# Attention: when the zeros for the expert slots are written

**Profiler page.** The page is one execution under the profiler, slowest core; times in us unless marked ns, Lnnn a source line. Parts: engine busy times, 40 slices in busy tenths (PEclk is TensorE's granted clock), DMA queues, the critical chain, the costliest instruction groups (busy, mean ns, idle before and its releaser), DMA issues. The chain is left out here.

```text
span 3153.3 us, 37163 instructions
## 1 busy us (share of the span) xinstructions
PE 2301.9 (73%) x11073; PEld 1429.5 (45%) x11073; DVE 1956.2 (62%) x2492; ACT 1082.4 (34%) x1724; POOL 963.3 (31%) x549
## 2 busy tenths in 40 slices
PE   7999566666666666673599495788887699259992
PEld 3444222222222222262455374555655577149991
DVE  4777599999999999866100341777876521324443
ACT  3545233333323323231111110556665121036661
POOL 1111276666666666402100202000000021233345
PEclk9999889989989989986799797889988889679996
DMA  3443577667567667265300447654542511367776
GB/s 138 155 157 145 182 227 220 203 192 231 175 193 216 190 211 225 99 218 218 121 27 10 151 177 268 238 108 91 108 127 80 197 62 41 127 220 284 279 267 247
DMA packets 252372, 537.89 MB, mean 171 GB/s; under 512 B 20564, under 2 KB 83300, under 8 KB 251588
## 3 DMA queue, kind: packets, MB, share of 16 engines
q1 hardware_dynamic: 240084, 494.68, 48.4%
q0 software_dynamic: 12144, 41.43, 3.4%
HBM read 376.46 MB, written 159.57 MB: 170 GB/s over the span
## 5 line engine op out<-in xcount | busy, mean ns | idle before, releaser
L596 POOL TENSOR_TENSOR scan_inp<-scan_du,scan_b_bc 128x1024 f32<-128x1024 f32 x256 | 601.1, 2352 | 373.8 <-DVE scan_h L611 311.9
L611 DVE TENSOR_TENSOR_SCAN scan_h<-scan_decay,scan_inp 128x1024 f32<-128x1024 f32 x256 | 582.1, 2279 | 36.4 <-POOL scan_inp L596 36.0
L673 PE MATMUL scan_ps_y<-scan_hc,scan_ident 128*128 128x512 f32 x1024 | 513.7, 626 | 76.2 <-DVE scan_y L623 76.2
L582 ACT ACTIVATE scan_decay<-scan_delta,scan_a_cur 128x1024 f32<-128x1024 f32 x256 | 286.2, 1118 | 639.8 <-DVE scan_h L611 639.7
L655 PE MATMUL scan_ps_c<-scan_cs,scan_sel 96*128 96x512 bf16 x512 | 160.5, 396 | 269.3 <-DVE scan_hc L635 236.7
L635 DVE TENSOR_TENSOR scan_hc<-scan_h,scan_ps_c 128x1024 f32<-128x1024 f32 x256 | 306.1, 1196 | 46.6 <-PE scan_ps_c L655 46.6
L673 PEld LDWEIGHTS scan_ps_y<-scan_hc,scan_ident 128*128 128x128 f32 x1024 | 203.3, 200 | 256.6 <-issue 137.3
L655 PEld LDWEIGHTS scan_ps_c<-scan_cs,scan_sel 96*128 96x128 bf16 x512 | 34.3, 100 | 478.0 <-DVE scan_hc L635 421.9
L1417 ACT ACTIVATE att_p<-att_sm,att_low 128x128 f32<-128x128 f32 (+7 forms) x256 | 199.2, 778 | 128.9 <-DVE att_low L1455 126.0
L1455 DVE CUSTOM_DVE_ANT_0 att_sm<-att_ps_s,att_mask 128x128 f32<-128x128 f32 (+7 forms) x256 | 192.3, 751 | 58.4 <-PE att_ps_s L1356 58.2
L1369 PE MATMUL att_ps_t<-att_ident,att_p 128*128 128x128 f32 x1152 | 191.3, 289 | 49.7 <-DVE att_pT L1483 35.7
(11 more groups left out here) (286 smaller groups left out, 4467.6 us busy)
## 6 DMA issues: line engine op xcount, KB each, us to landing
scan_b_bc<-s_b SPq DMA_DIRECT2D x256, 512.0 KB, 10.6
att_q<-s_q SPq DMA_DIRECT2D x32, 512.0 KB, 13.2
att_kT<-s_k SPq DMA_DIRECT2D x32, 512.0 KB, 15.1
s_xs<-att_zeros POOLq DMA_DIRECT2D x31, 512.0 KB, 27.4
moe_xs<-s_xs SPq DMA_DIRECT2D x31, 512.0 KB, 5.6
moe_wgu<-in_wg SPq DMA_DIRECT2D x31, 512.0 KB, 4.3
moe_wgu<-in_wu SPq DMA_DIRECT2D x31, 512.0 KB, 5.1
moe_wd<-in_wd SPq DMA_DIRECT2D x31, 512.0 KB, 4.3
```

What stands on the lines that cost most here:

```text
L582: nc.scalar.activation(decay[:, n % RD, :], delta[:, b, :], ACT.Exp, scale=a_cur[:, b, n:n + 1]).then_inc(exp_ok, 1)
L596: nc.gpsimd.tensor_tensor(inp[:, n % R, :], du[:, b, :], b_bc[:, k, :], ALU.mult).then_inc(inp_ok, 1)
L611: nc.vector.tensor_tensor_scan(h[:, n % NH_, :], decay[:, n % RD, :], inp[:, n % R, :], 0.0, ALU.mult, ALU.add).then_inc(scan_ok, 1)
L673: last = nc.tensor.matmul(ps_y[:, half * 512:half * 512 + 512], ident[:, :], hc[:, n % R, half * 512:half * 512 + 512], start=(n == 0), st ...
```

**Timings so far.**

- time, median of 3 runs (lowest, highest): 3154.43 us (3152.57, 3164.01)
- the profiled execution: its own time / its span: 3155.07 us / 3153.3 us
- busy in the whole span: PE, DVE, ACT, POOL: 73%, 62%, 34%, 31%
- attention: first load issued / first and last score product start: 1941.9 / 1979.3 and 2411.3 us
- one load of q, k, v of a half group: 9 transfers of 512 KB
- mask, identity: 512 KB, 64 KB
- writes of zeros: 31 of 512 KB, median 27.4 us from issue to landing
- loads of the second group: first one set up: 2039.4 us

**Reference program.**

```python
qkv = jnp.einsum('bsd,od->bso', x, w_project)          # 16 heads of 32
att = jnp.einsum('bhqd,bhkd->bhqk', q, k) / math.sqrt(HEAD_DIM)
att = jnp.where(causal[None, None, :, :], jnp.float32(-1000000000.0), att)
att = jax.nn.softmax(att, axis=-1)
out = jnp.einsum('bhqk,bhkd->bhqd', att, v)
...
for e in range(E):                                      # 16 experts, two per token
    routed = routed + mask[..., e:e + 1] * _swiglu(x, wg[e], wu[e], wd[e])
```

**Change tried.** In the loop over the writes of zeros GpSimd first waits for `norm_ok`: write number i is issued when 2i + 1 blocks of queries are done. `s.hold` is such a wait, followed by an increment of a semaphore that nobody waits for. Nothing else differs.

```diff
             pool.wait_ge(z_ok, Z + 1)
             with pool.Fori(0, N_TILES * SLOT_TILE // Z_ROWS) as i:
+
+                s.hold(pool, norm_ok, Z + NORM + i * 2 + 1)
                 nc.gpsimd.dma_start(rows(a["s_xs"], i * Z_ROWS, Z_ROWS), zeros[:, :, :]).then_inc(z_out, 16)
             pool.wait_ge(z_out, N_TILES * SLOT_TILE // Z_ROWS * 16)
```

**Estimate beforehand.** TensorE's 45.4 us wait for the identity was taken to bound the head of attention. Landing near 1969 us instead of 1979 takes about 10 us off, nothing added for late writes: 3145 us, range 3136 to 3157 us.

**Effect.** Run time stayed within half a per cent, down by 0.35%.

The kernel with the change takes 3145.03 us, the median of 9 runs (3136.78 to 3147.79), against 3156.55 us for 9 runs of the kernel before (3152.57 to 3164.01). The ratio is 0.9965 with a 95% interval of 0.9956 to 0.9974: 0.35% faster, clear of noise and inside half a per cent.

A forecast was written before the change was run, and what follows sets the result against it.

The forecast's parts named there:

- the size of the gain at the head: Before TensorE's first score product: 5.3 MB alone at 214 GB/s take 25 us, identity lands near 1969 us, about 10 us gained.
- how the zeros cost their time: First 38 us of attention's loads: 16.3 MB of zeros share the full DMA engines with 5.3 MB needed, done in some 37 us.
- The head of attention: TensorE's 45.4 us wait before its first score product, ended by the identity, shrinks about 10 us without zeros beside the loads.
- The other term: Head of attention: some 2 us from the issue of the first loads to their first bytes, added to the 25 us.
- Late writes at no cost: Among the blocks of queries: 31 later writes, 2.5 us each at 214 GB/s, find DMA room; nothing on the path.
- The way to slower: In attention: GpSimd's 31 issues hold up VectorE, 26 us back against 10, giving 3170 us; slower by over 0.5%: 0.06.
- The rest of the kernel: Behind the first score product: no change counted; the forecast gain was only the 10 us at the head.

**Why the prediction was right, and where it missed.**

The measured time, 3145.03 us, is the forecast one, 3145 us, and the main cause is the one forecast. That the two agree so closely is in part luck: the gain was forecast at 10 us below a median of three runs (3154.43 us) and measured 11.5 us below one of nine (3156.55 us). The step that missed is the size of the gain at the head, and how the zeros cost their time was not what sharing by bytes would give.

**The head of attention.** The forecast was that TensorE's first wait, ended by the landing of the identity, shrinks since the zeros no longer share the DMA engines with the first loads. That is the main cause of the measured 11.5 us. The wait went from 45.4 to 33.8 us. With all writes issued at once after the first block of queries the first wait shrank nearly as much (to 34.5 us, and 3146.59 us for the kernel), so only their absence from the head counts; with 8 of the 31 writes put back to the head the wait was 38.5 us.

**Its size.** The step took the whole 5.3 MB of first loads at 214 GB/s, for a landing near 1969 us and a gain of 10 us. The first product started at 1967.42 us in place of 1979.30 us, 11.9 us earlier, 0.3 us of which is an earlier start of the stage. The rate was read from a stretch in which the same loads of a later group ran without zeros, and it fits the loads of q and k: 212 GB/s from 1943 to 1963 us. It does not fit the rest: from 1962 us on, with v, mask and identity, 1.54 MB moved in 5.4 us, 285 GB/s, which is some 2 us less than at 214 GB/s. The other term, 2 us from issue to the first bytes, was also too large: the first bytes moved about 1 us after the issue. From the first issue to the first product it was 25.8 us, where the sum had 27.

**How the zeros cost their time.** The prediction had all 16.3 MB of zeros sharing the engines with the first loads. In the trace of the kernel before, 7.65 MB of them had moved when the first product started; at the 411 GB/s of the full engines that would be 18.6 us, against 11.6 us measured. The cost does not follow the bytes. The loads of q and k, in packets of 4 KB, moved 2.55 MB beside the zeros from 1949 to 1962 us and 2.72 MB without them. The load of v behind them comes in packets of 512 bytes, and beside the zeros it got one packet for each of theirs (970 and 973 packets in 10 us, but 0.57 and 3.53 MB): 10 us for what takes 2.4 us alone. These 7.6 us are most of the 11.6. This is read from the traces; no run changed the packets of v.

**Why q and k lost so little.** With the zeros the full engines moved 297 and 411 GB/s; the loads of q and k alone filled them at 212 GB/s; the zeros with little beside them moved 358 to 376 GB/s where they ran in the feed-forward stage, and 415 GB/s behind the first block. A load of q or k writes 32 partitions, the zeros come from 128. The Trainium skill, on its page "SBUF — State Buffer", section "Door 1: The DMA port swizzle", says that a transfer on partitions 0 to 31 reaches 8 of 16 ports, some 218 GB/s, and one on 128 partitions all of them, 436 GB/s. The measured 212 GB/s lies near the first figure, and the 411 and 415 GB/s with zeros lie below the second; that the ports are the reason was not tried here.

**Late writes at no cost.** The step was to put nothing on the path for the 31 writes among the blocks of queries. It holds: with all writes moved out of attention into an earlier stage the kernel took 3145.99 us (ratio 0.9971, 0.9960 to 0.9982, against 0.9965 for the change), and with twice as many late writes 3144.79 us.

**The way to slower.** GpSimd's issues were to hold up VectorE for 0.8 us each, 26 us in all. They take 0.71 us each, and VectorE is busy for 348.62 us in attention against 348.60 us before; nothing of it shows.

**The rest of the kernel.** The forecast let it run as before. In the first pair of traces attention took 446.8 us from its first product to its last block in place of 442.9 us, with TensorE busy 2.9 us longer for the same matmuls at a granted clock of 0.92 in place of 0.93, and the stretch behind it, to the next stage's first store, 1.8 us less. The late writes are not the reason: without any of them attention took 446.3 us. A second trace of each kernel gave 444.0 us before and 446.7 us after. But over two traces of the kernel before and six in which the first product starts earlier, attention is 3.1 us longer and the stretch behind it 3.0 us shorter, on average; both together took 480.4 and 482.9 us before, 480.5 to 484.6 us in the six. So this step held in sum, to within the 1 or 2 us by which such traces scatter, and the two medians are 11.5 us apart, about what the head gave. Why time moves from attention to the stretch behind it stays open; the clock alone does not explain it, since with twice as many late writes attention took 446.7 us with TensorE busy for no longer than before (374.06 against 374.81 us).

**What to carry to other kernels.**

A transfer that nobody needs for long should not be issued beside the first loads of a stage, where an engine waits for the last of them; one wait on the stage's first result is enough, and spacing the writes out brought nothing more. Size the gain by the rates that the needed loads reach when they run alone, kind by kind, found in another stretch of the same trace, and not by the bytes taken away. What a transfer costs another depends on the packets of both: look first at the needed load with the smallest ones. And where time is lost in one stretch, look whether the next one gives it back, and take a second pair of traces, before a few microseconds in a kernel of 3 ms are given a cause.

**What the runs showed of the hardware.**

A full share of the DMA engines does not tell their rate: it was 1.02 at 212 GB/s with loads that write 32 partitions each, and 1.04 at 411 GB/s with zeros from 128 partitions beside the loads. Two queues with work got about the same number of packets, not of bytes: 970 of the loads and 973 of the zeros in 10 us, 0.57 and 3.53 MB. Sixteen megabytes at up to 415 GB/s, issued at once behind the first block, left no trace in TensorE's busy time beside them (17.4 and 18.5 us of 20, against 17.5 and 18.4 us).

The clock of TensorE falls at the turn from group to group, where TensorE stands for some 3.5 us (in the kernel before to 0.50 from 2093 to 2105 us, the lower of its two levels), and how long it stays low differs: the same half group, with the same instructions, took 63.03 and 62.88 us in the two traces of before, 63.61 and 63.34 us in those of the change and 65.42 us with no writes in attention, at a mean granted clock of 0.86, 0.89, 0.87, 0.87 and 0.82. In the first trace of the change it also fell within a group, right after a stretch in which TensorE was busy 5.24 of 6 us at full clock. The first line is the same place in the kernel before, with TensorE busy 5.24 of 6 us ahead of it too, where the clock stayed up; the other two are the change:

```profile
2262.00:2268.00 6.00, 5.24 (x44) 2.99 (x43) 5.24 (x21) 3.69 (x12) 0.00 (x0) 1.00 0.74 192
...
2252.00:2258.00 6.00, 5.44 (x36) 3.24 (x38) 4.73 (x18) 3.25 (x10) 0.32 (x1) 0.59 0.80 195
2258.00:2264.00 6.00, 5.05 (x41) 3.06 (x37) 4.42 (x13) 2.72 (x9) 0.39 (x1) 0.84 0.99 203
```

That half group took 50.57 us in place of 48.60 us. In the second trace of the change it took 48.60 us again.
